# Swin block: a second buffer for the attention values, a new order of each step, contiguous block transposes

## The diff under test

Six things change together.

1. `vs` and `vbd` have two buffers each, taken by turns; a unit's DMAs wait for the `weighted` of the unit two before, and `vbd` is zeroed by GpSimd and not by VectorE.
2. The order of each engine's step and the table of PSUM banks are new. On TensorE `weighted` moves from the head of the next step to the end of the step, in front of `values` and not in front of `fc2_lo`; all four `values` now stand in the step's first half; the last two `fc2_hi` stand between the scores. On VectorE both copies of the values stand early in the step, and the `mean_var` of the first norm are in the step after its `stats`.
3. The block transpose reads 32 neighbouring tokens in each block and not every fourth token, so the tokens of `xtok` lie in another order: 104 partitions are used for its statistics and not 98.
4. With that order mean and reciprocal deviation leave in four DMAs, whose pieces are 8 bytes, and not in one with 32 bytes a partition.
5. At the start the query, key and value weights are loaded ahead of the first `x`, the first mean and deviation go out and in before most loads of `x`, the loads of units 2 to 6 are spread over the first steps, and the vectors of the second norm come by ScalarE's queue.
6. The bias products of the MLP stand behind the first `qkv` on TensorE.

The diff, cut to its core:

```diff
-        st = [sb(f"st{i}", [TP, PAIRS, 6]) for i in range(2)]
-        mv = [sb(f"mv{i}", [TP, PAIRS, 2]) for i in range(2)]
-        ve = [sb(f"ve{i}", [TP, PAIRS]) for i in range(2)]
+
+        LP = (96 + T % 128, TP)
+        st = [sb(f"st{i}", [LP[i], PAIRS, 6]) for i in range(2)]
+        mv = [sb(f"mv{i}", [LP[i], PAIRS, 2]) for i in range(2)]
+        ve = [sb(f"ve{i}", [LP[i], PAIRS]) for i in range(2)]
         rs = sb("rs", [TP, PAIRS])
...
-        vbd = sb("vbd", [128, 2, PAIRS, 3, WP])
-        vs = sb("vs", [TP, PAIRS, C])
+        vbd = sb("vbd", [128, 2, 2, PAIRS, 3, WP])
+        vs = sb("vs", [TP, 2, PAIRS, C])
...
-                sp.dma_start(spread_out[u % 2].rearrange("(p b) q -> p b q", b=PAIRS), mv[0][:, :, :]).then_inc(s_mr_out, 16)
+                for r in range(3):
+                    sp.dma_start(spread_out[u % 2, 128 * r:128 * r + 128].rearrange("(b t) q -> t b q", b=PAIRS), mv[0][32 * r:32 * r + 32]).then_inc(s_mr_out, 16)
+                sp.dma_start(spread_out[u % 2, 384:T], mv[0][96:LP[0], 0, :]).then_inc(s_mr_out, 16)
 
             def stats_in(u):
-                sp.wait_ge(s_mr_out, 16 * (u + 1))
+                sp.wait_ge(s_mr_out, 16 * 4 * (u + 1))
...
             load_groups(0)
-            load(0, 0)
             for at, c0, m in qkv_columns():
                 sp.dma_start(raw_q[0][:, at:at + m], qkv_wt[0:CM, c0:c0 + m]).then_inc(s_raw[0], 16)
+            load(0, 0)
             load_groups(1)
+            stats_out(0)
+            stats_in(0)
+            load_groups(2)
             load(0, 1)
 
...
-                if u > 0:
-                    sp.wait_ge(s_pe["o"], nth(u - 1, 1, 0))
-                src = vs[:, 2 * c:2 * c + 2, :].rearrange("p j (a e d) -> p (j a) e d", a=3, e=2)
-                dst = vbd[:, :, 2 * c:2 * c + 2, :, :].rearrange("p i j a d -> p i (j a) d")
+                if u > 1:
+
+                    sp.wait_ge(s_pe["o"], nth(u - 2, 1, 0))
+                src = vs[:, u % 2, 2 * c:2 * c + 2, :].rearrange("p j (a e d) -> p (j a) e d", a=3, e=2)
+                dst = vbd[:, u % 2, :, 2 * c:2 * c + 2, :, :].rearrange("p i j a d -> p i (j a) d")
                 for wi in range(2):
                     for e in range(2):
                         sp.dma_start(dst[WP * e:WP * e + N, wi, :, DH * e:DH * e + DH],
-                                     src[N * wi:N * wi + N, :, e, :]).then_inc(s_vbd, 16)
-
-            for i in range(2, AHEAD):
-                load(0, i)
+                                     src[N * wi:N * wi + N, :, e, :]).then_inc(s_vbd[u % 2], 16)
+
             for t in range(UNITS + 7):
                 if t < UNITS:
-                    if t > 1:
+                    if t > 2:
                         load_groups(t)
+                    if 1 < t < AHEAD:
+                        load(0, t)
                 if 0 <= t - 2 < UNITS:
-                    stats_in(t - 2)
+                    if t - 2 > 0:
+                        stats_in(t - 2)
                 if 0 <= t - 4 < UNITS:
-                    spread(t - 4, 0)
                     spread(t - 4, 1)
+                if 0 <= t - 3 < UNITS:
+                    spread(t - 3, 0)
                 if 0 <= t - 1 < UNITS:
-                    stats_out(t - 1)
+                    if t - 1 > 0:
+                        stats_out(t - 1)
...
-                    claim(u, [("o", 0), ("o", 1)], (s_vbd, VMOVES, VMOVES - 1), (s_ptc, PAIRS, 0))
+                    pe.wait_ge(s_vbd[u % 2], nth(u // 2, VMOVES, VMOVES - 1))
+                    claim(u, [("o", 0), ("o", 1)], (s_ptc, PAIRS, 0))
...
                 u = units(t)
-                if u[2] is not None:
-                    weighted(u[2], 0)
-                    weighted(u[2], 1)
-                    weighted(u[2], 2)
-                    weighted(u[2], 3)
+                if u[0] is not None:
+                    values(u[0], 0)
                 if u[4] is not None:
                     fc2_lo(u[4], 3)
-                    fc2_hi(u[4], 4)
-                    fc2_hi(u[4], 5)
+                if u[0] is not None:
+                    qkv(u[0], 4)
...
+                if u[3] is not None:
+                    fc2_hi(u[3], 4)
+                    fc2_hi(u[3], 5)
+                if u[0] is not None:
+                    scores(u[0], 2)
+                if u[2] is not None:
                     x2_channels(u[2], 1)
+                if u[1] is not None:
+                    probs_t(u[1], 3)
+                if u[0] is not None:
+                    scores(u[0], 3)
+                if u[1] is not None:
+                    weighted(u[1], 0)
+                    weighted(u[1], 1)
+                    weighted(u[1], 2)
+                    weighted(u[1], 3)
...
                 nc.vector.transpose(xtok.rearrange("p b (c d) -> p c b d", d=32),
-                                    xg[:, u % XG].rearrange("p c (t b) -> p c b t", b=PAIRS)).then_inc(s_tr, 1)
+                                    xg[:, u % XG].rearrange("p c (b t) -> p c b t", b=PAIRS)).then_inc(s_tr, 1)
...
-                if not (isinstance(u, int) and u == 0):
-
-                    dve.wait_ge(s_vbd, nth(u - 1, VMOVES, VMOVES - 1))
+                if u > 1:
+
+                    dve.wait_ge(s_vbd[u % 2], nth(u // 2 - 1, VMOVES, VMOVES - 1))
                 dve.wait_ge(s_pe["vt"], nth(u, 2, c))
-                nc.vector.tensor_copy(vs[:, 2 * c:2 * c + 2, :], bank("vt", c)[0:TP, 0:2 * C].rearrange("p (j n) -> p j n", j=2)).then_inc(s_vs, 1)
+                nc.vector.tensor_copy(vs[:, u % 2, 2 * c:2 * c + 2, :], bank("vt", c)[0:TP, 0:2 * C].rearrange("p (j n) -> p j n", j=2)).then_inc(s_vs, 1)
...
-            for t in (qm, km, qr, kr):
+            for t in (qm, km, qr, kr, vbd):
...
```

More of the change, by code:

```diff
@@ L56 @@
 SMALL = 16 * 6
-REST = 16 * (6 + 4 + MT)
-BANK_USES = [("o", 0, 2, 2), ("o", 1, 1, 2), ("qkv", 4, 7, 0), ("fc1", 0, 0, 3), ("vt", 0, 3, 0),
[5 rows of a table removed]
+REST = 16 * (4 + MT)
+BANK_USES = [("vt", 0, 5, 0), ("qkv", 4, 7, 0), ("vt", 1, 6, 0), ("fc1", 0, 4, 3), ("fc1", 1, 1, 3),
[5 rows of a table added]
 BANK_OF = {(n, i): b for n, i, b, lag in BANK_USES}
@@ L200, in swin_block_program @@
         s_bq = sem("qkv_bias_loaded")
+        s_n2 = sem("second_norm_loaded")
         s_rest = sem("other_small_loaded")
@@ L203, in swin_block_program @@
         s_zero = sem("pads_zeroed")
-        s_zero_qk = sem("pads_of_queries_and_keys_zeroed")
+        s_zero_qk = sem("pads_of_queries_keys_and_values_zeroed")
         s_scaled = sem("weights_scaled")
@@ L229, in swin_block_program @@
         s_vs = sem("values_in_sbuf")
-        s_vbd = sem("vbd_ready")
+        s_vbd = [sem(f"vbd_ready_{i}") for i in range(2)]
         s_mx = sem("row_max")
@@ L422, in _ @@
                     sp.dma_start(raw_p[1][h * CR:(h + 1) * CR, d0:d0 + m], proj_wt[CM:C, c0:c0 + m]).then_inc(s_raw[1], 16)
-            for vec, cols in ((n2w, 4), (n2b, 6)):
-                norm_vector(sp, vec, cols, s_rest)
             for m in range(MT):
@@ L501, in _, with hidden_bias_products @@
             last.then_inc(s_bias_mm, 1)
[L502 to L508, removed]
             pe.wait_ge(s_zero, 1)
-            pe.wait_ge(s_zero_qk, 4)
+            pe.wait_ge(s_zero_qk, 5)
             pe.wait_ge(s_split, 1)
+            def hidden_bias_products():
+                pe.wait_ge(s_n2, SMALL)
+                pe.wait_ge(s_raw[2], 16 * 3)
+                for m in range(MT):
+                    ps = psum[:, spare_1, m:m + 1]
+                    nc.tensor.matmul(ps, raw_1[0][:, m * 128:(m + 1) * 128], nwb[:, 6:7], start=True, stop=False)
+                    last = nc.tensor.matmul(ps, raw_1[1][0:CR, m * 128:(m + 1) * 128], nwb[0:CR, 7:8], start=False, stop=True)
+                last.then_inc(s_bias_mm, 1)
             def project(u, j):
@@ L590, in weighted @@
                     block, side = (wi, p) if p < 2 else (2, wi)
-                    last = nc.tensor.matmul(ps, vbd[0:KP, wi, j, p, :], pt[:, j, block, N * side:N * side + N],
+                    last = nc.tensor.matmul(ps, vbd[0:KP, u % 2, wi, j, p, :], pt[:, j, block, N * side:N * side + N],
                                             start=True, stop=True)
@@ L599, in qkv @@
                 five(bank("qkv", tile)[0:m, 0:T], wq, c0, m, [p[:, :] for p in x1]).then_inc(s_pe["qkv"], 1)
+                if u == 0 and tile == 4:
+                    hidden_bias_products()
             def values(u, j):
@@ L624, in step @@
                 if u[4] is not None:
+                    fc2_lo(u[4], 4)
                     fc2_lo(u[4], 5)
+                if u[0] is not None:
+                    values(u[0], 1)
+                    values(u[0], 2)
                 if u[3] is not None:
@@ L628, in step @@
                 if u[0] is not None:
-                    values(u[0], 0)
-                    values(u[0], 1)
+                    values(u[0], 3)
                 if u[3] is not None:
                     fc1(u[3], 1)
+                if u[0] is not None:
```

(236 more changed lines are left out.)

38 lines of the change are left out of this document (1 added, 37 removed), and 10 rows, old and new, of the table BANK_USES.

## The computation

```python
xl = _ln(jnp.transpose(x, (0, 2, 3, 1)), norm1_w, norm1_b)
xl = jnp.roll(xl, shift=(-3, -3), axis=(1, 2))
# xw: windows of 49 tokens, (1024, 49, 192)
qkv = jnp.einsum('bnc,oc->bno', xw, qkv_w) + qkv_b
...
attn = jax.nn.softmax(jnp.einsum('bnhd,bmhd->bhnm', q, k) * scale, axis=-1)
out = jnp.einsum('bhnm,bmhd->bnhd', attn, v).reshape(Bw, N, C)
out = jnp.einsum('bnc,oc->bno', out, proj_w) + proj_b
...
xl = _ln(xl, norm2_w, norm2_b)          # after the windows and the shift are undone
h = jax.nn.gelu(jnp.einsum('bhwc,oc->bhwo', xl, fc1_w) + fc1_b, approximate=False)
h = jnp.einsum('bhwo,co->bhwc', h, fc2_w) + fc2_b
return jnp.transpose(h, (0, 3, 1, 2)) + x
```

## Where the time went without the edit

| What | Value |
| --- | --- |
| time, median of 3 runs | 3142.04 us (3140.3 to 3142.78) |
| time of the profiled execution | 3141.32 us |
| its span | 3139.5 us |
| TensorE matmuls busy | 2916.0 us (93%) |
| VectorE busy | 2641.6 us (84%) |
| ScalarE busy | 2679.8 us (85%) |
| GpSimd busy | 1298.8 us (41%) |
| granted TensorE clock, mean | 0.996 |
| mean share of the DMA queue q1 | 29.4% of 16 engines |
| chain that ended last: TensorE / SyncE's queue / DMA / VectorE | 57% / 24% / 9% / 5% |
| block transpose `xtok<-xg`, median of 128 | 1566 ns |

### Profiler output for the unedited kernel

One profiled execution on the slowest core, in us unless ns is written; L12 is line 12 of the kernel. 1 busy time (PEld: TensorE's weight loads), 2 busy tenths in 40 slices (PEclk: granted clock), 3 DMA queues, 4 the chain that ended last, 5 costly groups with the idle time before them and its releaser, 6 DMA issues.

```text
span 3139.5 us, 74916 instructions
## 1 busy us (share of the span) xinstructions
PE 2916.0 (93%) x26284; PEld 2826.4 (90%) x26284; DVE 2641.6 (84%) x7212; ACT 2679.8 (85%) x5500; POOL 1298.8 (41%) x1548
## 2 busy tenths in 40 slices
PE   3899999999999999999999999999999999999998
PEld 2899999999999999999999999999998999999998
DVE  5888888888888888888888888888888888888885
ACT  1788888888888888888888888888888888888886
POOL 1444444434444444344444434434443443444442
PEclk9999999999999999999999999999999999999999
DMA  4222322333232233323323323332322333233221
GB/s 96 55 66 67 76 66 65 75 68 67 68 75 66 65 71 72 67 67 75 67 65 73 70 65 71 72 67 67 76 66 64 71 72 66 66 72 71 65 55 28
DMA packets 606164, 213.11 MB, mean 68 GB/s; under 512 B 461411, under 2 KB 589156, under 8 KB 605796
## 3 DMA queue, kind: packets, MB, share of 16 engines
q1 hardware_dynamic: 602468, 206.64, 29.4%
q10 hardware_dynamic: 3328, 1.68, 0.2%
HBM read 130.69 MB, written 38.94 MB: 54 GB/s over the span
## 4 chain that ended last, share of the span: by engine, by line
PE 57%; SPq 24%; DMA 9%; DVE 5%; issue 4%; ACT 0%; POOL 0%; POOLq 0%; ACTq 0%
SPq L441 23%; DMA vbd<-vs 9%; PE psum L591 6%; PE psum L566 6%; PE psum L572 4%; PE psum L546 4%; PE psum L317 4%; PE psum L319 4%; PE psum L318 4%; PE psum L320 4%; PE psum L321 4%; PE psum L547 3%; PE psum L548 3%; PE psum L567 3%; PE psum L557 2%
## 5 line engine op out<-in xcount | busy, mean ns | idle before, releaser
L1198 POOL TENSOR_TENSOR pr<-pr,rc 98x294 f32<-98x294 f32 x512 | 346.7, 686 | 1103.2 <-DVE rc L1040 1103.2
L742 ACT ACTIVATE hh<-psum,b 128x392 fp32r<-128x392 f32 x768 | 450.5, 587 | 47.8 <-PE psum L558 23.7
L745 ACT ACTIVATE hf<-psum,b 128x392 f32<-128x392 f32 x768 | 445.8, 581 | 6.3
L546 PE MATMUL psum<-hh,w2h 128*128 128x392 f32 x768 | 274.6, 358 | 153.1 <-DVE yr L1017 153.1
L1047 DVE COPY vs<-psum 98x384 f32<-98x384 f32 x256 | 142.8, 558 | 319.4 <-DMA vbd<-vs 263.1
L1004 DVE TENSOR_TENSOR hl<-hf,hh 128x392 fp32r<-128x392 f32 x640 | 399.0, 624 | 10.8 <-ACT hf L745 10.8
L1171 POOL TENSOR_TENSOR ve<-mv,eps 98x4 f32<-98x4 f32 x256 | 80.3, 314 | 590.1 <-DVE mv L962 590.1
L546 PEld LDWEIGHTS psum<-hh,w2h 128*128 128x128 f32 x768 | 144.4, 188 | 176.2 <-issue 170.4
L967 DVE TENSOR_SCALAR xn<-psum,mv,rs 98x192 f32<-98x192 f32 x512 | 230.0, 469 | 78.1 <-POOL rs L1175 78.1
L557 PE MATMUL psum<-hl,w2h 128*128 128x392 f32 x768 | 275.0, 358 | 0.0
L780 ACT ACTIVATE km<-psum,bk,half_k 128x392 f32<-128x392 f32 x256 | 160.2, 677 | 134.4 <-PE psum L321 134.4
(11 more groups left out here) (144 smaller groups left out, 10467.4 us busy)
## 6 DMA issues: line engine op xcount, KB each, us to landing
bc<-mean_rstd SPq DMA_DIRECT2D x128, 392.0 KB, 3.6
vbd<-vs SPq DMA_DIRECT2D x1024, 36.8 KB
xg<-in_x SPq DMA_DIRECT2D x368, 96.0 KB, 2.4
xt<-in_x SPq DMA_DIRECT2D x112, 194.5 KB, 2.7
out<-xt SPq DMA_DIRECT2D x112, 194.5 KB, 1.9
xt<-in_x SPq DMA_DIRECT2D x112, 97.2 KB, 2.5
out<-xt SPq DMA_DIRECT2D x112, 97.2 KB, 2.1
xg<-in_x SPq DMA_DIRECT2D x128, 3.8 KB, 2.0
```

What stands on the lines that cost most here:

```text
L546: nc.tensor.matmul(ym, w2h[:, m, 0:CM], hh[:, b, :], start=a, stop=False)
L742: nc.scalar.activation(hh[:, m % HB, :], bank("fc1", m)[:, 0:T], ACT.Gelu, bias=b1[:, m:m + 1]).then_inc(s_hh, 1)
L745: nc.scalar.activation(hf[:, m % HB, :], bank("fc1", m)[:, 0:T], ACT.Gelu, bias=b1[:, m:m + 1]).then_inc(s_gelu, 1)
```

## Timing with the edit

New time over old: 0.9378, so faster.

The changed kernel takes 2945.41 us (2943.59 to 2946.55), the kernel before 3141.17 us beside it: a ratio of 0.9378, 95% interval 0.9361 to 0.9394. That is 6.2% faster, 196 us.

The account below looks back on a forecast made before the run. TensorE was taken to bound the kernel, held back once a unit by a closed loop. From 3142 us, about 90 us net (153 less 64 of new waits) and 12 us at the start gave 3040 us, range 2985 to 3115 us.

Parts of the forecast that it names:

- The loop: Once a unit: attention product, SyncE's eight issues, transfer, VectorE's copy, second MLP product; second buffers cut it, at most 153 us less.
- the stop: TensorE standing still before the second MLP product, 1.2 us a unit, 153.1 us in all, while VectorE waits for transfers.
- 0.5 us of new waits a unit: On TensorE, with ScalarE and VectorE over 90% busy and every step reordered: 64 us of the gain comes back.
- TensorE's own work: TensorE's arithmetic over the whole kernel, claimed to stay the same, so no gain was counted for it.
- The start: At launch the chain passes a group load begun at 40.67 us; with later units' loads pushed back, 12 us less.
- The transposes: VectorE's block transposes, perhaps faster on neighbouring tokens; VectorE time off the chain, claimed to give little.
- The way to the other side: 8-byte mean and deviation, or evictions before scores, stop TensorE over 1.7 us a unit: near 3200 us; slower by over 0.2%: 0.13.

## Afterwards

### Why the prediction was right or wrong

The kernel takes 2945.41 us where it took 3141.17 us, and the main cause is the opened loop of the value buffers. Before, VectorE's copy of a unit's values waited for the transfers of the unit before (263.1 us in all), these for the attention products of the unit before that, and TensorE in turn stood behind VectorE (153.1 us in all, before the second MLP product). With a second `vs` and `vbd` put alone into the kernel before, all else in its old order, the kernel took 2954.65 us, which is 184 of the 196 us. With either of the two buffers alone it took 2953.92 and 2954.70 us.

**The loop was the right mechanism, and TensorE stood still because of it.** The forecast read it from the chain. The chain's shares agree afterwards: SyncE's queue fell from 24% to 1%. The 153 us that the forecast gave to the stop went in full: TensorE's idle time before the second MLP product is 0.0 us after.

**The estimate that 0.5 us of new waits a unit would come back on TensorE failed.** It took 64 us off the gain and is the largest part of the miss; without it the same sum gives 3142 - 153 - 12 = 2977 us, already under the low end of 2985 us. It reasoned that ScalarE and VectorE, busy over 90% of a shorter unit, and every step reordered, must stop TensorE somewhere. Measured: 0.0 us in the steady stretch; TensorE was busy 1200.00 of 1200 us. Even with the old, slower transposes in the new kernel, VectorE busy 1118.31 of 1200 us, it was so. A share of 93% on an engine beside the bound one was no cost here. Nor did the old order of the steps have such waits, as the run with the two buffers alone shows.

**TensorE's own work was taken as unchanged, and its busy time fell by 25.8 us.** The sum put this at nothing, since the arithmetic stays the same. The 26,284 matmuls are indeed the same, but they were busy 2916.0 us before and 2890.2 us after, and 2884.6 us with the two second buffers alone, so this came with the opened loop as well. One part can be read: the six products a unit whose first follows the stop took 358 ns each on the mean before, and 347 ns with the two buffers alone in the old order (355 ns in the full change, where they stand in another place). A steady unit therefore shrank from 23.76 to 22.40 us, by 1.36 us, of which the stop is 1.25 us in the steady stretch. Why the other matmuls are shorter was not isolated.

**The start was sized about right.** 12 us were forecast, from loads that are pushed back; the first attention product starts at 71.2 us where it started at 85.8 us, and the group load on the chain begins at 19.96 us where it began at 40.67 us. The kernel before and the one with two buffers alone (86.6 us) have both the old start and the old order of the steps, so how the 14.6 us divide between the new loads and the new order is open. They make up the rest between 2954.65 and 2945.41 us; the new order itself brought nothing in the body (2836.5 us, against 2832.5 us with the old order and two buffers).

**The transposes brought nothing, as forecast**, though they really are faster, 967 against 1566 ns. With the old transposes and the single transfer of mean and deviation the changed kernel took 2941.20 us, level with the full change; put alone into the kernel before they gave 3148.91 us, a ratio of 1.0028, since VectorE then waits 344.3 us for the transfers and not 263.1 us. With the four transfers that they bring they even cost some 5 us at the start: in these two pairs the first attention product starts at 71.2 and not 65.8 us, and at 90.3 and not 85.8 us.

The Trainium skill, "SBUF — State Buffer", section "Door 1: The DMA port swizzle", states that SBUF has lines of 16 bytes, that each access which crosses to a new line pays a penalty, and that f32 can be strided for free up to 4 elements. The old pattern steps by exactly four f32, 16 bytes, so each read falls in a new line. The trace agrees with the penalty, with 1566 against 967 ns for the same 128x768 elements, and it shows that a step of 4 is not free here; that the lines are its cause no run isolates.

**The way to the other side did not come.** The forecast gave a chance to mean and deviation in 8-byte pieces, or to the scores waiting for ScalarE's evictions, stopping TensorE each unit. No stop of TensorE in the steady stretch ends with either, and over the whole launch 7.3 us of idle time are listed before the scores, 3.8 us of them put down to ScalarE.

In TensorE's time the 197.7 us by which the span fell are 153.1 us of the stop, 25.8 us of busy time and 18.8 us of other idle time, nearly all of it in the first 200 us. The forecast had 153 us less 64 us for the first, nothing for the second and 12 us for the third.

The Trainium skill, "Perfetto Trace Analysis", section "Optimization Strategy", states that a gap repeating on the engine that should be saturated can mean that there are too few buffers for the next tile. The trace agrees: before, TensorE stopped 51 times in 1,200 us and VectorE waited 126 times in the launch for the transfers; with a second `vs` alone none of either is left.

### What to carry to other kernels

When one engine stops once a unit, follow the chain until it comes back to the same engine: a closed loop through single buffers has a length of its own. Here opening either of the two links that were tried took the whole stop away. Then forecast the engine's bare work as the new unit; here the steady unit less its stop, 23.76 - 1.25 = 22.51 us, comes close to the 22.40 us measured. Take off new waits only where another loop of nearly that length can be named in the rows; that a neighbour is over 90% busy was no such loop here. A faster operation on an engine that waits for that loop was worth nothing: the engine only waited longer.

### What the runs showed of the hardware

A block transpose of 128x768 f32 took 967 ns with neighbouring elements read and 1566 ns with every fourth one.

GpSimd's subtraction of 128x392 elements (`hl<-hf,hh`) took 1032 ns in the kernel before and 1776 ns after, in the same form. With two buffers in the old order it took 1037 ns and in the new order with old transposes 1784 ns, so it goes with the new order, and with it what runs beside the instruction. After, VectorE runs two subtractions beside it whose inputs both lie in SBUF (start us, us, engine, line, op, out<-in, shapes, count):

```profile
1543.44 1.78 POOL L1213 TENSOR_TENSOR hl<-hf,hh 128x392 fp32r<-128x392 f32 x1 [2.90 <-ACT hf L763]
```

```profile
1543.77 0.56 DVE L1027 TENSOR_TENSOR hl<-hf,hh 128x392 fp32r<-128x392 f32 x1
1544.36 1.28 DVE L1019 TENSOR_TENSOR x_r<-yr,x_r 64x392 fp32r<-64x392 f32 x1
```

VectorE's `x_r<-yr,x_r` is stretched as well, from 560 ns on the mean before to 1257 ns. Before, the same GpSimd instruction began at 1535.56 us and took 1.03 us, and VectorE's operations that began within that time were a subtraction and a reduction that read PSUM, and one small aggregate (0.17 us). That the two engines hold each other up there is a reading of these rows; no run moved one of them alone. GpSimd is off the chain, and it cost nothing here.

With one buffer in the new order, and TensorE stopping twice a unit for about 6 to 7 us, the mean granted clock was 0.83 over the steady stretch. With one stop of at most 3.2 us a unit, in the kernel before, it was 1.00, as it was without stops.
